# Two outputs of a sedenion product from three products per pair of inputs

### Which function is being tuned?

```python
wf = jnp.einsum('ijk,jde->idke', SED_TABLE, w_sed)   # M[i, j, i ^ j] = +1 or -1, else 0
xw = get_window(layer_norm(x)) @ wf.reshape(16 * d, 16 * d)
y = gelu(reverse_window(xw)) @ proj_w + proj_b
x = x + y
h = gelu(layer_norm(x) @ fc1_w + fc1_b) @ fc2_w + fc2_b
x = x + h
```

### Which lines change?

For two neighbouring inputs x0, x1 and two neighbouring outputs, the four products with the matrices A, B (A x0 + B x1 and B x0 + A x1, up to signs) become three: A (x0 +- x1), which both outputs share, and (B -+ A) x1 and (B -+ A) x0 for one each. The sums of weights (`wsum`) and inputs (`xsum`) are made by GpSimd. The last 64 channels of the inputs (two products per pair) and window 2 stay as they were, as does the whole of group 0. Each group from 1 on has `mains` in place of windows 0 and 1: 5 products per pair instead of 6.

```diff
+            def weight_sums(part):
+                some = bass.ts(part // 2, NK // 8)
+                one, two = (wmm.rearrange("p (q e) c -> p q e c", e=2)[:, some, e] for e in (1, 0))
+                nc.gpsimd.tensor_tensor(wsum[:, part % 2, some], one, two, (ALU.add, ALU.subtract)[part % 2]).then_inc(sums_set, 1)
+            def input_sums():
+                pool.wait_ge(xm_set.sem, xm_set.after(head, f"{NG - 1}"))
+                one, two = (xm[:].rearrange("p (q e) w -> p q e w", e=2)[:, :, e] for e in (0, 1))
+                for i, op in enumerate((ALU.add, ALU.subtract)):
+                    nc.gpsimd.tensor_tensor(xsum[:, i], one, two, op).then_inc(sums_set, 1)
...
+            def main_terms(g):
...
+                for p in pairs:
...
+                    yield p, (plus if r > 0 else less)["shared"], wmm[:, j, :], xsum[:, int(r * u < 0), p, :]
+                    yield p, (plus if q > 0 else less)["y"], wsum[:, int(q * u > 0), j // 2, :], xm[:, 2 * p + 1, :]
+                    yield p, (plus if t > 0 else less)["v"], wsum[:, int(t * r > 0), j // 2, :], xm[:, 2 * p, :]
+                    for what, h in (("y", 0), ("v", 1)):
+                        a, b = sign[2 * p][k + h], sign[2 * p + 1][k + h]
+                        yield p, (plus if a > 0 else less)[what], wkt[:, (2 * p) ^ (k + h), :], (tpp if a * b > 0 else tpm)[:, p, :]
...
                 if m == 0:
-                    window(g, 0)
+                    window(g, 2)
                     proj(m)
-                    window(g, 1, pairs[:2])
+                    mains(g, pairs[:4])
                     turn_sums(m)
-                    window(g, 1, pairs[2:])
+                    mains(g, pairs[4:])
                 else:
                     proj(m)
-                    window(g, 0)
+                    mains(g, pairs[:4])
                     turn_sums(m)
-                    window(g, 1)
+                    mains(g, pairs[4:])
                 back(f"M{m}")
-                window(g, 2)
+                if m:
+                    window(g, 2)
                 fc1(m)
```

The six sums of a group are evicted together:

```diff
+            def negative_mains(g):
+                act.wait_ge(wdone.sem, wdone.after(step_of_windows(g), f"{g}.0"))
+                act.wait_ge(ypre_set.sem, ypre_set.after(step_of_windows(g - 1), last_tile(g - 1)))
+                nc.scalar.activation(neg[:, 0:2, :].rearrange("p a w -> p (a w)"), wps[:, 0, WT:3 * WT], ACT.Copy)
+                nc.scalar.activation(neg[:, 2, :], wps[:, 1, 0:WT], ACT.Copy).then_inc(neg_set.sem, 1)
...
+            def add_mains(g):
...
+                nc.vector.tensor_tensor(shared_part[:], wps[:, 0, 0:WT], neg[:, 0, :], ALU.subtract).then_inc(part_set.sem, 1)
...
+                nc.vector.tensor_tensor(ypre[:, 0:2, :], shared_part[:].unsqueeze(1).broadcast_to([P, 2, WT]), neg[:, 1:3, :],
+                                        ALU.subtract).then_inc(rest_set.sem, 1)
...
+                nc.vector.tensor_tensor(both, wps[:, 1, WT:3 * WT], both, ALU.add).then_inc(ypre_set.sem, 1)
```

In the first stage of layer 1 the normalising of an incoming group goes from VectorE to ScalarE (as scale and bias, the bias made by two more small operations of GpSimd), the sign turn from GpSimd to VectorE, and GpSimd makes an eighth of the weight sums in each of eight steps, and the input sums at the end:

```diff
+            def normalise(q):        # ScalarE, in the first stage alone
...
+                    nc.scalar.activation(xt[:, r, j, :], xt[:, r, j, :], ACT.Identity, bias=trs[:, r2, 3, j:j + 1],
+                                         scale=trs[:, r2, 1, j:j + 1]).then_inc(normed.sem, 1)
...
+            def turn_sign(g):        # VectorE
...
+                nc.vector.tensor_scalar(tpm[:, g], tpp[:, g], sgn[:, 1:2], None, ALU.mult).then_inc(tpm_set.sem, 1)
```

In layer 0 the four loads of layer 1's weights are issued one at a time, the gather of `ud` (the skip term) comes at state 8 in place of state 2, the taps of the third convolution are shared out otherwise over the states, and the shift of the layer norm is worked out on GpSimd:

```diff
+        NEXT_AT = [(NS - 2, 8), (NS - 2, 12), (NS - 1, 1), (NS - 1, 5)]
...
-                if n.off == NS - 2 and s == 6:
-                    load(act, next_loads, next_in)
+                if n.off >= NS - 2 and (n.off, s) in NEXT_AT:
+                    i = NEXT_AT.index((n.off, s))
+                    load(act, next_loads[i:i + 1], next_in)
...
-                    if S and s == 2:
+                    if S and s == 8:
                         gather_up(n, "ud", (n, s))
...
-            WHOLE1, WHOLE2 = (0, 4, 8, 9), (0, 1, 5, 9)
+            WHOLE1, WHOLE2 = (0, 4, 8, 9), (0, 3, 7, 9)
...
-                        dve.wait_ge(rstd_set.sem, rstd_set.after(n, "x"))
-                        nc.vector.scalar_tensor_tensor(rstd[:, 2, :], mv[:, :, 0], -1.0, rstd[:, 1, :], ALU.mult, ALU.mult).then_inc(shift_set.sem, 1)
+                pool.wait_ge(rstd_set.sem, rstd_set.after(n, "x"))
+                nc.gpsimd.tensor_tensor(rstd[:, 3, :], rstd[:, 1, :], rstd[:, 2, :], ALU.mult).then_inc(shift_set.sem, 1)
```

More of the change, by code:

```diff
@@ L188, in layer0 @@
         st6, mv = sb("st6", [P, ND, 6]), sb("mv", [P, ND, 2])
-        rstd = sb("rstd", [P, 3, ND])
+        rstd = sb("rstd", [P, 4, ND])
         og = sb("og", [P, ND, TC])
@@ L242, in layer0 @@
         scaled = count("scaled", [(f"{s}", "S", 1) for s in range(ST)])
-        turned = [(f"{s}", "O", 1) for s in range(ST - 2, ST)] + [(s, "S", 1) for s in ["ud", *map(str, range(ST - 2))]]
+        turned = [(f"{s}", "O", 1) for s in range(ST - 2, ST)] + [(s, "S", 1) for s in [*map(str, range(6)), "ud", *map(str, range(6, ST - 2))]]
         gathered, nine = count("gathered", turned), count("nine", turned)
@@ L261, in layer0 @@
         mv_set = count("mv_set", [("x", "O", 1)])
-        veps_set, rstd_set = count("veps_set", [("x", "O", 1)]), count("rstd_set", [("x", "O", 1)])
+        veps_set, rstd_set = count("veps_set", [("x", "O", 2)]), count("rstd_set", [("x", "O", 1)])
         shift_set = count("shift_set", [("x", "O", 1)])
@@ L499, in block @@
                 return nc.tensor.matmul(gather_flat[:, bass.ts(b, P)], src[:, b % ND, bass.ts(b // ND, P)], ident[:], is_transpose=True,
-                                        start=(s == "ud" and b in (0, 4, 8)), stop=(s == ST - 1 and b in (3, 7, 8)))
+                                        start=(s == 0 and b in (0, 4, 8)), stop=(s == ST - 1 and b in (3, 7, 8)))
             def gather_up(n, s, at):
                 src = ud if s == "ud" else prod[:, slot(n, s)]
-                if s == "ud":
-                    pe.wait_ge(ud_set.sem, ud_set.after(n.shift(-1), "x"))
+                if s == 0:
                     if on("O", n):
@@ L512, in gather_up @@
                         pe.wait_ge(xin_set.sem, xin_set.after(n.shift(-1), "2"))
+                if s == "ud":
+                    pe.wait_ge(ud_set.sem, ud_set.after(n.shift(-1), "x"))
                 else:
@@ L1095, in emit @@
                         nc.vector.tensor_scalar(rstd[:, 0, :], mv[:, :, 1], EPS, None, ALU.add).then_inc(veps_set.sem, 1)
+                        nc.vector.tensor_scalar(rstd[:, 2, :], mv[:, :, 0], -1.0, None, ALU.mult).then_inc(veps_set.sem, 1)
                     if S:
                         scan(n, s, ND - 1)
-                    if O and s == 7:
-                        dve.wait_ge(rstd_set.sem, rstd_set.after(n, "x"))
-                        nc.vector.scalar_tensor_tensor(rstd[:, 2, :], mv[:, :, 0], -1.0, rstd[:, 1, :], ALU.mult, ALU.mult).then_inc(shift_set.sem, 1)
                     if n.off == NS and s == 8:
@@ L1183, in layer1 @@
         xt = sb("xt", [BL, TURN, NB, CH])
[L1184 removed]
+        tst, tmv, trs = sb("tst", [BL, NB, 6]), sb("tmv", [BL, 2, NB, 2]), sb("trs", [BL, 2, 4, NB])
         xm = sb("xm", [P, NK, WT])
         tpp, tpm = sb("tpp", [P, NK // 2, WT]), sb("tpm", [P, NK // 2, WT])
[L1189 removed]
+        neg, ypre, ym = sb("neg", [P, 4, WT]), sb("ypre", [P, 3, WT]), sb("ym", [P, 3, WT])
+        wsum, xsum, shared_part = sb("wsum", [P, 2, NK // 2, P]), sb("xsum", [P, 2, NK // 2, WT]), sb("shared_part", [P, WT])
         x2_a, x2_b = sb("x2_a", [P, 2, GT]), sb("x2_b", [HALF, 2, GT])
@@ L1239, in layer1 @@
         tst_set = count("tst_set", None, [f"{q}.{j}" for q in groups for j in range(NB)])
+        tmean, tshift = (count(name, None, [q for q in groups if "H" in q]) for name in ("tmean", "tshift"))
         tmv_set, tve, trs_set = count("tmv_set", None, groups), count("tve", None, groups), count("trs_set", None, groups)
@@ L1247, in of_windows @@
             return Count(sem(name), when, [(e, "H" if e[0] == "0" else "E", 1) for e in events])
-        wtile = [f"{g}.{t}" for g in gs for t in range(3)]
+        wtile = [f"{g}.{t}" for g in gs for t in ((2, 0, 1) if g == "0" else (0, 2) if g != "1" else (2, 0))]
         wdone, neg_set, ypre_set = of_windows("wdone", wtile), of_windows("neg_set", wtile), of_windows("ypre_set", wtile)
         ym_set = of_windows("ym_set", gs)
+        sums_set = sem("sums_set")
+        part_set, rest_set = (count(name, "E", gs[1:]) for name in ("part_set", "rest_set"))
         x2_set, xa_set, xs_set = count("x2_set", "E", ab(gs)), count("xa_set", "E", ab(gs)), count("xs_set", "E", ab(gs))
@@ L1261, in step_of, with last_tile @@
             return head if "H" in name else rest
+        def last_tile(g):
+            return f"{g}.{ {0: 1, 1: 0}.get(g, 2)}"
         def step_of_windows(g):
@@ L1310, in rstd @@
```

(85 more changed lines are left out.)

8 lines of the change are left out of this document (3 added, 5 removed).

### What did one profiled run look like?

How to read it: one execution, slowest core, us unless ns; L and a number is a source line. 1 busy time by engine, 2 the same in 40 slices (tenths; PEclk the granted TensorE clock), 3 DMA queues, 4 the chain that set the end, 5 groups by cost and what they waited for, 6 DMA issues and landing times. The chain is left out here.

```text
span 737.2 us, 10568 instructions; the slowest of 8 cores (731.4 to 737.2 us)
## 1 busy us (share of the span) xinstructions
PE 637.9 (87%) x3759; PEld 514.7 (70%) x3759; DVE 524.4 (71%) x834; ACT 388.5 (53%) x759; POOL 411.2 (56%) x275
## 2 busy tenths in 40 slices
PE   8997688789788977994675569799999999999998
PEld 5674475557556744772465456589999999999997
DVE  6797998999999999996899996585244233232434
ACT  2756766776786669654855764354223124132143
POOL 3299898789888988996699883473000000000000
PEclk9998999799899999998767688879999999999999
DMA  8346444345433434357423310400000000000000
GB/s 175 57 130 112 95 102 110 73 88 93 99 90 76 109 95 94 85 110 177 136 82 112 97 33 1 96 1 2 1 13 9 5 13 1 14 13 1 14 1 25
DMA packets 38692, 48.65 MB, mean 66 GB/s; under 512 B 7152, under 2 KB 37872, under 8 KB 38384
## 3 DMA queue, kind: packets, MB, share of 16 engines
q1 hardware_dynamic: 35520, 44.36, 26.3%
q10 hardware_dynamic: 3120, 3.62, 1.8%
HBM read 45.90 MB, written 2.06 MB: 65 GB/s over the span
## 5 line engine op out<-in xcount | busy, mean ns | idle before, releaser
L904 POOL TENSOR_TENSOR drive<-du,brow 128x1152 f32<-128x1152 f32 x95 | 252.3, 2656 | 8.7 <-DVE du L1016 8.7
L1005 DVE TENSOR_TENSOR_SCAN hst<-far,carry,drive 128x384 f32<-128x384 f32 x160 | 155.3, 1001 | 13.1 <-ACT far L715 13.0
L499 PE MATMUL gather<-ident,prod 128*128 128x128 f32 x864 | 126.2, 298 | 29.7 <-ACT gather L715 29.3
L715 ACT ACTIVATE far<-delta,aneg 128x384 f32<-128x384 f32 x192 | 110.7, 583 | 65.4 <-DVE hst L1005 56.3
L499 PEld LDWEIGHTS gather<-ident,prod 128*128 128x128 f32 x864 | 112.4, 155 | 41.4 <-issue 36.0
L1404 PE MATMUL wps<-xm,weights 128*128 128x144 f32 x768 | 129.3, 291 | 1.0 <-POOL tpm L1332 1.0
L879 POOL TENSOR_TENSOR prod<-hst,crow 128x384 f32<-128x384 f32 x96 | 98.5, 1026 | 52.0 <-DVE hst L1005 34.9
L1308 POOL TENSOR_SCALAR trs<-tmv 96x3 f32<-96x3 f32 x16 | 4.3, 266 | 205.9 <-DVE tmv L1618 205.3
L1404 PEld LDWEIGHTS wps<-xm,weights 128*128 128x128 f32 x768 | 108.1, 192 | 3.8 <-POOL tpm L1332 1.7
L494 PE MATMUL cps<-low,pick_r 128*128 128x384 f32 x96 | 53.0, 552 | 52.4 <-DVE prod L995 52.4
L995 DVE TENSOR_TENSOR prod<-hst,cps 128x768 f32<-128x768 f32 x96 | 89.0, 927 | 5.0 <-issue 3.4
(11 more groups left out here) (223 smaller groups left out, 1170.3 us busy)
## 6 DMA issues: line engine op xcount, KB each, us to landing
brow<-rows_dram SPq DMA_DIRECT2D x96, 192.0 KB, 3.2
crow<-crows_dram SPq DMA_DIRECT2D x96, 192.0 KB, 3.4
out_dram<-x_a SPq DMA_DIRECT2D x8, 144.0 KB, 1.8
weights<-wmm_dram ACTq DMA_DIRECT2D x1, 1024.0 KB, 9.5
weights<-wkt_dram ACTq DMA_DIRECT2D x1, 1024.0 KB, 14.3
x_a<-x_dram SPq DMA_DIRECT2D x1, 936.0 KB, 8.7
out_dram<-x_b SPq DMA_DIRECT2D x8, 72.0 KB, 2.0
weights<-wmt_dram ACTq DMA_DIRECT2D x1, 512.0 KB, 15.7
```

The lines of the kernel that those rows point to most:

```text
L499: return nc.tensor.matmul(gather_flat[:, bass.ts(b, P)], src[:, b % ND, bass.ts(b // ND, P)], ident[:], is_transpose=True, start=(s == "ud ...
L715: nc.scalar.activation(decay[m], delta[:, par, m, :], ACT.Exp, scale=aneg[:, m, s:s + 1]).then_inc(decayed.sem, 1)
L904: nc.gpsimd.tensor_tensor(drive[:, t % RING], du[:], brow[:, t % RING, :].unsqueeze(1).broadcast_to([P, ND, TC]), ALU.mult).then_inc(drive ...
L1005: nc.vector.tensor_tensor_scan(hst[:, s % RING, m, :], decay[m], drive[:, s % RING, m, :], carry[:, s, m:m + 1] if n.off else 0.0, ALU.mul ...
```

### How long did it take before?

| | |
|---|---|
| time, median of 3 runs | 739.15 us (737.85 to 739.17) |
| the profiled execution | 739.0 us |
| its span, slowest core (core 7) | 737.2 us |
| spans of the 8 cores | 731.4 to 737.2 us |
| TensorE busy | 637.9 us (87%) |
| VectorE busy | 524.4 us (71%) |
| ScalarE busy | 388.5 us (53%) |
| GpSimd busy | 411.2 us (56%) |
| TensorE, VectorE busy in 200 to 300 us | 81.9 and 94.7 us of 100 |
| TensorE, VectorE busy in 540 to 560 us | 20.0 and 5.7 us of 20 |
| mean granted TensorE clock, core 7 | 0.933 |

### What was predicted before the run?

It took TensorE to bound every group of layer 1. Gains of 14.2 - 3 + 1.5 + 4 + 1 = 17.7 us, taken from 739.15 us, gave 721.5 us, between 715 and 728.

### What happened to the run time?

Run time went down by 0.92%.

The changed kernel took 731.98 us (median of 4 runs, 731.43 to 732.83) against 739.14 us, a ratio of 0.9908 (95% interval 0.9891 to 0.9926): 1% faster, 7.2 us, where 17.7 us had been forecast. The profiled execution has a span of 729.8 us (core 5; the cores lie between 726.5 and 729.8 us, before between 731.4 and 737.2 us).

The account below looks back on a forecast made before the run.

Parts of the forecast that it names:

- The first stage of layer 1: Layer 1's first stage: cheaper sign turn on VectorE, ScalarE about as full as TensorE; net gain of 1.5 us.
- The saving on the last sign turn: End of layer 1's first stage: GpSimd's sign turn of 1.92 us should take about 0.4 us on VectorE.
- the strongest way to end slower: Layer 1: TensorE gaps of some 2.5 us in seven groups and eight first-stage steps, 743 us; chance of slower 0.02.
- Layer 0: Layer 0: weight loads spread out, gather and taps moved; given 5 us together.
- The loads: Layer 0: ScalarE's next-layer weight loads stand 5.1 us ahead of one decay; spread out, most is hidden, 4 us.
- The moved gather and taps: Layer 0: moving the gather and the taps gains 1 us.
- The products: Layer 1, seven groups: 80 passes in place of 96 save 2.03 us each, 14.2 us, all on the path.
- the shorter half still covers the statistics: Layer 1 groups: the second half, 5.07 us in place of 6.08, still covers statistics and normalising between the two transposes.
- The wait at group 0: Layer 1, group 0: third window moved ahead, so TensorE idles between transposes back and fc1, about 3 us, once.

Follow-up runs that it names:

- The layer 0 part alone: The kernel before with only the change's layer 0 items (weight loads, gather of `ud`, taps, shift) and nothing of layer 1: 726.13 us, ratio 0.983.

### Why was the prediction wrong?

The forecast was 721.5 us (715 to 728), and the kernel took 731.98. The direction was right, the size was not, for one step that failed and several that were mis-sized.

**The first stage of layer 1 was given a net gain of 1.5 us; it lost 13.9 us. This is the main cause.** The step added up what each engine has to do (the sign turn cheaper on VectorE, ScalarE about as full as TensorE) and did not follow the order in which VectorE's program waits. The sign turn came to stand ahead of the next group's addition and behind ScalarE's last eviction, which closed a ring of waits through VectorE, TensorE and ScalarE of 4.9 us a step, where TensorE alone had set 3.5 (both read from the traces; about 0.6 us of each turn was VectorE held beside GpSimd's weight sums). And VectorE, which used to finish its part early and convert the MLP weights in that time, now came to them after the last sign turn, with group 0's subtractions behind them: TensorE waited 5.2 us and then ran a window of 48 passes, the first part of it at half the clock (granted 0.50 from 510 to 516 us), in 8.5 us, not 5.9. Of that wait 2.45 us were one conversion held beside GpSimd's input sums. With the sign turn put one step later the kernel took 727.2 us, with the conversions behind the subtractions 722.7, with both 718.7, against 732.0; the two gains of 4.8 and 9.4 us nearly add up to the 13.4 of both. With the engines of the stage put back as before it took 721.0 us. In the traces the stage takes 48.8 us in the kernel before, 62.7 in the changed one, and 50.8 with both orders mended: of the 15.4 us by which the term was wrong, 11.9 are two lines of order.

The other 3.5 us are the new share-out itself, 2.0 us slower where 1.5 faster had been forecast. The saving on the last sign turn, 1.92 us on GpSimd and some 0.4 on VectorE by the forecast, did not come: the last one took 1.92 us on VectorE too, beside GpSimd's input sum, in the changed kernel and with both orders mended. And with the orders mended a step takes 3.9 us, 3.5 of them ScalarE's work and 0.4 its wait for GpSimd's shift.

Of the strongest way to end slower that the prediction named, gaps opening in each group and in each step of the stage by the normalising on ScalarE, the sums and the longer evictions, such gaps came in the stage alone, and the order opened most of them. Its price of 743 us does not follow from its terms: fifteen gaps of 2.5 us are 37.5 us, which would be 759 us.

**Layer 0 was given 5 us; it brought 12.6 us.** The layer 0 part alone took 726.1 us. The loads, sized at 4 us from one wait of 5.1 us, brought 8.4 alone (730.3 us). That wait was read wrongly: it stands behind a store of ScalarE that follows the loads and took 4.93 us to issue, 0.31 us with the loads apart. The loads themselves had taken 7.6 us of ScalarE's program just ahead of it. Around the two, VectorE waited 8.9 us for decays on the slowest core, and 1.4 us with the loads apart: 7.5 us less, 6.7 to 7.7 on the four slowest cores and 2.8 to 4.9 on the others. Those four are the cores on which the last load took longest to issue (5.2 to 6.1 us, 2.0 to 2.8 on the others). The kernel ends with its slowest core, and that one ended 10.7 us earlier with the loads apart; 3.2 of these are not followed to rows. The moved gather and taps with the shift, put at 1 us, brought the other 4.2; which of them did was not tried. That loads issued apart hide their cost was right, and both terms were less than half of what they measured.

**The products were given 14.2 us; the loop shows 13.7.** 80 passes take 10.20 us where 96 took 12.16, in all of seven groups without a gap. That the shorter half still covers the statistics held as well.

**The wait at group 0 was given 3 us; it cost 4.4 us.** From the end of the second half to fc2 the changed kernel takes 8.85 us (532.54 to 541.39) where a steady group needs 4.5 for the same transposes and fc1. 2.6 us are the wait forecast; the rest is the lower clock behind it, granted at 0.66 in the mean from 536 to 541 us, with fc1's passes at 0.24 us in place of 0.13. The sum had priced the wait and not what the wait does to the clock.

The errors went against each other, and by luck: 15.4 us too much for the stage and 1.9 for the loop (0.5 for the products, 1.4 for the wait), 7.6 too little for layer 0 by the run of it alone. That leaves 9.7 us too optimistic, and the forecast was off by 10.5. Without the stage's loss it would have been too high, not too low: with both orders mended the kernel takes 718.7 us.

### What carries over to other kernels?

When an operation moves to another engine, write down that engine's program in order and ask what stands behind the new wait; an operation can often stand one step later, if its reader comes a step later too; here that move alone gave 4.8 us. Work that used to fill an engine's spare time (here eight conversions, 5.1 us) goes onto the path when the engine gets a later last task, so put it behind what others wait for. Look at which instruction a wait stands behind before a term is sized from it: the row of 5.1 us belonged to a store, and the burst of loads ahead of it had a wait of its own. On several cores, size a gain from all of them, the slowest one first: a cost that differs by core may be what makes one of them the slowest.

### What did the runs show of the hardware that had not been expected?

- VectorE's sign turn of 128x144 f32 took 0.29 us alone, 0.92 to 0.96 us beside GpSimd's weight sum of 0.72 us, and 1.92 us beside GpSimd's sum of 128x1152, ending with it; a cast of 128x768 took 0.55 and 3.00 us. An addition of two SBUF tensors, 0.67 us, took 1.21 us when it began just behind GpSimd's weight sum of 0.73 us (484.44 and 484.38). The Trainium skill ("SBUF — State Buffer", Who interferes with whom) states both cases, the cast or `tensor_scalar` in a two-port mode and the operation with two SBUF inputs beside a reading GpSimd, and the trace agrees.
- The same sign turn took 0.38 to 2.27 us on GpSimd in the kernel before, 1.92 us in the middle.
- The issue of a load in ScalarE's queue took 0.36 us for the first of four in a row, 2.0 to 6.1 us by core for the fourth, and 0.55 us for that same load where it stood alone. A store issued on that queue just behind the four loads took 2.9 to 5.4 us to issue by core, and 0.31 to 0.36 us with the loads apart.
- A wait of 5.16 us of TensorE was followed by a stretch at a granted clock of 0.50 (1.2 of 2.4 GHz, 510 to 516 us), in which the window of 48 passes took 8.54 us; with the wait taken away 66 passes ran in 8.35 us, 0.127 us each.
